# Scores of two batches in one product: block-diagonal keys laid out by DMA, one copy of q's diagonal refilled in halves

## The chip, the core and the metric

The kernel runs on one core of a Trainium2 chip. The metric is the device time of one execution in microseconds. A core has four engines that compute, each with an instruction queue of its own that runs in order: TensorE (PE, matrix products into PSUM), VectorE (DVE), ScalarE (ACT) and GpSimd (POOL). SyncE (SP) issues all the DMA transfers here. The engines meet at semaphores only.

## The reference

x and ctx are 32 batches of 64 channels by 512 positions, in float32. Eight heads of eight channels each attend to a window of 16 positions around their own. Then comes a feed-forward layer with 4-bit weights:

```python
q = Wq @ layernorm(x) + bq;  k = Wk @ ctx + bk;  v = Wv @ ctx + bv     # 64 x 64 each, per batch
# k, v padded by 8 at the left and 7 at the right; position t sees columns t .. t+15
dots[h, t, w] = sum_d q[h, d, t] * k[h, d, t + w] * 8 ** -0.5
out = softmax_w(dots) applied to v's window
x = x + Wo @ out + bo
x = x + (layernorm(x) @ dequantised_W).astype(float16) + bias
```

## The kernel before, in words

**Steps.** Four batches are worked at a time, so there are 8 steps (`STEPS`). They are two pairs (`PAIRS`, index `pr`) of two batches: the two batches of a pair lie on rows 0 to 63 and 64 to 127 of one tile. The 512 positions are cut into 32 blocks (`NU`) of 16 queries (`QB`), and each block sees 32 keys (`KB`). `TP` is 528, the padded length.

**Scores as a product with a diagonal.** One matrix product computes the scores of one block, for one batch and all eight heads. Its stationary operand is q's diagonal `q_diag`: 64 rows (channels) by 128 columns (8 heads by 16 queries), zero wherever a channel is not of the column's head. The moving operand is 64 rows by 32 keys. To keep accuracy, q and k are each split in two float16 numbers, a main part and a remainder ("rest"), and three of the four part products are added up. The diagonal is filled by DMA: `spread_q` (L317) issues eight transfers (one for each head) for each pair, into tiles that were zeroed once; `q_diag` is there twice, for even and odd steps, and so is `k_parts`, in which k's parts are used in place.

**Banks and slots.** A step has 8 slots. In slot s, a bank of scores s+1 is written by PE (`scores`, L880), 48 products: 8 blocks (an octet), two pairs, three part products, of one side only (batch 0 or 1 of the pairs, rows 0 to 63 or 64 to 127). Then DVE takes the maxima of 32 keys (`maxima`, L681), PE subtracts them with a product with minus the identity (`shift_scores`, L905), ACT takes exp into `probs` (`exp_bank`, L538) and writes the window's mask back into the bank for its next use (`window_bank`, L547). Three banks (`ps_s`) rotate. For each two banks DVE sums rows and inverts (L687), and POOL multiplies (L417).

**The lagged rest of the slot.** PE's order in a slot is written out by hand (L971): the values product of six slots ago (`values`, L926: 24 products of 128 rows by 64 columns per quad of blocks), the shift, the transposes of four slots ago (`turn_probs`, L912), the scores of the next slot, and then one or two pieces of other work: slots 0 to 2 the turn and the feed-forward of two steps ago (L958, L964), slots 2 to 5 the projections of q, k and v for the next step (L856, L864, L872), slots 5 and 6 the output projection of the step before (L944). In slot 7 the scores written are bank 0 of the next step. ACT copies out of PSUM (L501 to L585), DVE makes the remainder of the turned probabilities (L697), v's diagonals (`v_diagonals`, L668), the residual (L702), the moments (L652, L711) and the output (L722). Steps 2 and 3 and steps 4 and 5 are two rounds of one loop; the others are written out.

**The q and k path.** ACT writes q in float32 and as float16 main part (L501), POOL subtracts them to the remainder (L397); the same for k (L514, L406). When q's remainder of a pair is there, SP spreads it, in slots 4 and 5 (L336). The first bank of a step waits for both spreads and k's remainder (L883). The next q may be written over `q_parts` when the spread has landed, for which both ACT (L509) and POOL (L402) wait.

**SP's queue.** In a step: stores of two steps ago and the load of x (slots 2, 3), the spreads (slots 4, 5), the load of ctx (slot 5), the second load of x for the residual (slot 7). SP waits in order too: what stands behind a waiting transfer waits.

Of the kernel before, what the change touches and what calls it, by code (L numbers as in the profile page):

```python
# [101 lines left out]
def build(nc, x, ctx_in, wq, bq, wk, bk, wv, bv, wo, bo, qweight, qzeros, scales, g_idx, bias, out):  # L102
# [4 lines left out]
    with ExitStack() as es:  # L107
# [124 lines left out]
        q_spread = [sem(f"q_spread{i}") for i in range(PAIRS)]  # L232
# [30 lines left out]
        SPREAD = 16 * H  # L263

# [5 lines left out]
        def bank_of_probs(k):  # L270

            return probs[:, k // 2, :, k % 2:NB:2, :]

        def zeros_of_q(par, pr):
            return q_diag[par][:, pr, :, :, :].rearrange("p u h t -> p (u h t)").bitcast(F32)
# [15 lines left out]
        def _(sp):  # L291
# [25 lines left out]
            def spread_q(at, pr):  # L317
                sp.wait_ge(q_rest, at.after(2, pr))
                if pr == 0:
                    if at.k < 2:  # L320
                        sp.wait_ge(q_zeroed[at.k], 2)
                    else:
                        sp.wait_ge(scored, at.shift(-1).before(8))
# [49 lines left out]
            for pr in range(PAIRS):  # L373
                spread_q(Step(0, 0), pr)
# [7 lines left out]
        def _(pool):  # L382
# [14 lines left out]
            def rest_of_q(at, pr):  # L397

                pool.wait_ge(q_out, at.after(2, pr))
                if at.k > 0:  # L400

                    pool.wait_ge(q_spread[pr], at.before(SPREAD))  # L402
                pool.tensor_tensor(q_parts[:, pr, 1, :], q32[:, :], q_parts[:, pr, 0, :],  # L403
                                   ALU.subtract).then_inc(q_rest, 1)

            def rest_of_k(at, pr):  # L406
                pool.wait_ge(k_out, at.after(2, pr))
                real = slice(LEFT, LEFT + T)
# [637 lines left out]
```

## Time and profile before

| what | us |
|---|---|
| median of 3 runs | 383.37 (381.31 to 383.67) |
| the profiled execution, its own time | 383.84 |
| its span in the profile | 382.0 |
| PE busy | 319.2 |
| DVE busy | 297.8 |
| ACT busy | 275.7 |
| POOL busy | 167.8 |

The profile is one execution; its rows are in microseconds from the start of the span. PE products are pipelined, so the duration of a single one is longer than the distance between two. In square brackets a timeline row has the idle time of the engine just before it and what ended it.

### The profile page before, as it was taken

The numbers are of one execution on the slowest core, as the hardware profiler recorded it, in microseconds if no ns is written. First come the engines' busy times: TensorE is split into PE (matmuls) and PEld (weight loads), VectorE is DVE, ScalarE is ACT, GpSimd is POOL, SyncE is SP. The second block draws the span as 40 slices with busy tenths as digits, with TensorE's granted clock in tenths as the row PEclk, the third lists the DMA queues.
The fourth block names the chain that finished last, engine by engine and source line by source line (L and its number), as shares of the span: only waits on it lengthen the run. The fifth ranks groups of instructions, "written<-read, shape, count | busy, mean of one in ns | idle before, by whom it ended". The sixth has DMA issues, their size and how long they took to land.

```text
span 382.0 us, 12960 instructions
## 1 busy us (share of the span) xinstructions
PE 319.2 (84%) x5341; PEld 218.8 (57%) x5341; DVE 297.8 (78%) x498; ACT 275.7 (72%) x625; POOL 167.8 (44%) x123
## 2 busy tenths in 40 slices
PE   0846669889988998899599998899889989797934
PEld 0314235766675667666486667566756676664621
DVE  5227997998789978996849898988899789977433
ACT  3832445889788977897658959896889778558531
POOL 4490363367254715472435625571547154304000
PEclk9985566989999999999959999999999999689978
DMA  3563135313610454046402362246202610101101
GB/s 124 132 47 113 57 21 36 113 57 26 90 57 30 99 41 116 3 119 45 120 2 86 49 77 73 66 66 60 93 29 43 45 57 3 58 3 55 58 0 55
DMA packets 143956, 23.14 MB, mean 61 GB/s; under 512 B 135060, under 2 KB 135192, under 8 KB 143900
## 3 DMA queue, kind: packets, MB, share of 16 engines
q1 hardware_dynamic: 143900, 22.31, 30.4%
q8 instruction: 45, 0.74, 0.8%
q14 instruction: 11, 0.09, 0.1%
HBM read 13.91 MB, written 4.19 MB: 47 GB/s over the span
## 4 chain that ended last, share of the span: by engine, by line
PE 37%; DVE 34%; issue 12%; ACT 12%; SPq 2%; DMA 2%; POOL 0%; DVEq 0%; ACTq 0%; POOLq 0%
DVE v_diag L677 10%; PE ps_s L898 9%; PE ps_m L953 6%; PE ps_o L937 5%; DVE row_max L683 4%; PE ps_m L876 4%; PE ps_t L921 4%; DVE row_sum L689 3%; DVE pt L699 3%; DVE stats L638 3%; PE ps_m L967 3%; ACT att L570 3%; PE ps_m L870 2%; PE ps_s L908 2%; ACT pt L559 2%
## 5 line engine op out<-in xcount | busy, mean ns | idle before, releaser
L420 POOL TENSOR_TENSOR probs<-probs,inv_sum 128x1024 f32<-128x1024 f32 x32 | 61.3, 1914 | 76.8 <-DVE inv_sum L695 76.7
L898 PE MATMUL ps_s<-k_parts,q_diag 64*128 64x32 f16 x3072 | 88.5, 175 | 6.4 <-issue 6.4
L898 PEld LDWEIGHTS ps_s<-k_parts,q_diag 64*128 64x128 f16 x3072 | 82.1, 94 | 19.9 <-issue 19.9
L937 PEld LDWEIGHTS ps_o<-pt,v_diag 128*128 128x128 f16 x1536 | 53.8, 100 | 43.4 <-issue 30.0
L543 ACT ACTIVATE probs<-ps_s 128x512 f32<-128x512 f32 x64 | 38.3, 599 | 53.9 <-PE ps_s L908 53.7
L937 PE MATMUL ps_o<-pt,v_diag 128*128 128x64 f16 x1536 | 58.1, 196 | 16.6 <-DVE v_diag L677 6.8
L677 DVE TENSOR_SCALAR v_diag<-v_parts,batch_of_row 128x2048 f16<-128x2048 f16 x64 | 64.6, 1041 | 9.1 <-PE ps_o L937 9.0
L570 ACT ACTIVATE att<-ps_o 32x128 f32<-32x128 f32 x256 | 67.7, 265 | 5.3 <-PE ps_o L937 3.0
L683 DVE TENSOR_REDUCE row_max<-ps_s 128x16 bf16<-128x512 f32 x64 | 42.8, 670 | 22.0 <-PE ps_s L898 20.8
L414 POOL TENSOR_TENSOR v_parts<-vt,v_parts 128x1024 f16<-128x1024 f32 x16 | 36.8, 2301 | 42.9 <-ACT v_parts L535 42.9
L699 DVE TENSOR_TENSOR pt<-ps_t,pt 128x512 f16<-128x512 f32 x64 | 43.6, 682 | 12.8 <-ACT pt L559 12.7
L921 PE MATMUL ps_t<-ident,probs 128*128 128x128 f32 x256 | 41.5, 287 | 0.5 <-issue 0.5
L559 ACT ACTIVATE pt<-ps_t 128x512 f16<-128x512 f32 x64 | 38.2, 597 | 1.6
L393 POOL TENSOR_TENSOR rstd<-mean_var,minus_half 128x2 f32<-128x2 f32 x16 | 14.6, 911 | 56.3 <-DVE mean_var L650 56.3
L908 PE MATMUL ps_s<-row_max,minus_ident 128*128 128x512 bf16 x64 | 26.8, 418 | 14.9 <-DVE row_max L683 14.9
L689 DVE TENSOR_REDUCE row_sum<-probs 128x32 f32<-128x1024 f32 x32 | 38.6, 1207 | 0.0
L550 ACT ACTIVATE ps_s<-window 128x512 f32<-128x512 f32 x64 | 38.2, 596 | 0.1
L921 PEld LDWEIGHTS ps_t<-ident,probs 128*128 128x128 f32 x256 | 33.3, 149 | 4.8 <-issue 1.1
L953 PE MATMUL ps_m<-att,wo_t 128*128 128x512 f32 (+2 forms) x72 | 31.8, 568 | 1.2 <-ACT att L570 1.2
L967 PE MATMUL ps_m<-w_ffn,x2t 128*128 128x512 f16 x128 | 31.1, 388 | 1.1 <-DVE x2t L719 1.1
L403 POOL TENSOR_TENSOR q_parts<-q,q_parts 128x512 f16<-128x512 f32 x16 | 21.2, 1327 | 19.5 <-ACT q_parts L511 19.5
L666 DVE STREAM_TRANSPOSE vt<-v 128x1024 f32<-128x1024 f32 x16 | 19.7, 1234 | 10.6 <-ACT v L526 10.6
(88 smaller groups left out, 398.0 us busy)
## 6 DMA issues: line engine op xcount, KB each, us to landing
x_sb<-in_x SPq DMA_DIRECT2D x8, 512.0 KB, 3.6
c_sb<-in_ctx SPq DMA_DIRECT2D x8, 512.0 KB, 3.9
q_diag<-q_parts SPq DMA_DIRECT2D x128, 32.0 KB, 2.4
xr_sb<-in_x SPq DMA_DIRECT2D x8, 512.0 KB, 3.4
result<-x SPq DMA_DIRECT2D x16, 256.0 KB, 2.1
x<-in_L_ffn_qweight SPq DMA_DIRECT2D x4, 256.0 KB, 4.2
bias_sb<-in_L_ffn_bias SPq DMA_DIRECT2D x1, 128.0 KB
ff<-in_L_xattn_Wq SPq DMA_DIRECT2D x1, 32.0 KB
```

Source lines behind the costliest of these rows:

```text
L420: pool.tensor_tensor(src, src, inv_sum[:, o % 2, :].unsqueeze(2).broadcast_to([P, CELLS, KB]), ALU.mult).then_inc(normed, 1)
L559: act.activation(pt[:, q % 2, 0, :, :], ps_t[q % 2][:, :].rearrange("p (u c) -> p u c", c=P), ACT.Copy).then_inc(p_main, 1)
L570: op = act.activation(*of_head(at, q, h), ACT.Copy)
L677: op = dve.tensor_scalar(v_diag[:, :, blocks, :, b, :], src, batch_of_row[:, b:b + 1], None, ALU.mult)
L683: dve.tensor_reduce(row_max[:, k % S_BANKS, :], ps_s[k % S_BANKS][:, :].rearrange("p (c w) -> p c w", w=KB), AX.X, ALU.max).then_inc(maxed, 1)
L689: dve.tensor_reduce(row_sum[:, o % 2, :], probs[:, o, :, :, :].rearrange("p u b w -> p (u b) w"), AX.X, ALU.add).then_inc(summed, 1)
L699: dve.tensor_tensor(pt[:, q % 2, 1, :, :], ps_t[q % 2][:, :].rearrange("p (u c) -> p u c", c=P), pt[:, q % 2, 0, :, :], ALU.subtract).then ...
L898: last = pe.matmul(bank[:, cell:cell + KB], q_diag[at.par][rows, pr, qp * NU + blk, :, :] .rearrange("p h t -> p (h t)"), k_parts[at.par][ ...
L921: last = pe.transpose(ps_t[q % 2][:, j * P:(j + 1) * P], probs[:, q // 2, 4 * (q % 2) + j, :, :].rearrange("p b w -> p (b w)"), ident[:, :])
L937: last = pe.matmul(ps_o[:, cell:cell + 64], v_diag[:, vp * 2 + half, 4 * q + j, :, :, :] .rearrange("p h b c -> p (h b c)"), pt[:, q % 2, ...
L953: last = pe.matmul(ps_m[pr][:, quads[0] * 64:(quads[-1] + 1) * 64], wo_t[:, 2 * pr + half, :], att[at.par][:, some, half, :], start=half = ...
L967: last = pe.matmul(ps_m[pr][:, :], x2t[:, pr, n * P:(n + 1) * P], w_ffn[:, n % KC, :], start=n == 0, stop=n == 2 * KC - 1)
```

## The change

One product now computes the scores of a block for both batches of a pair. Its stationary operand is 128 rows by 128 columns: q's diagonal of both batches, as it lay before. The moving operand is 128 rows by 64 columns, block diagonal: rows 0 to 63 have keys in the first 32 columns and zeros in the others, rows 64 to 127 the other way round. `k_diag` holds these keys, twice (for even and odd steps), with zeros written once. A bank is then 4 blocks of all four batches, 24 products; there are as many banks as before, of the same size, and `probs` is filled in one run of 512.

The keys come into `k_diag` by four DMA transfers a step (`spread_k`: pair by batch, 64 rows by two parts by 512 positions, 128 KB each) out of a single `k_parts`. `q_diag` is there once, in two halves of 16 blocks. A half is refilled when the banks that read it (0 to 3, 4 to 7) have been scored, in eight transfers of 32 KB as before. SP does this in slot 5 (k of pair 0, then the first half of q), slot 6 (k of pair 1, then the load of ctx) and slot 7 (the residual's load, then the second half of q, which waits for bank 7 of the running step). PE waits for k and for the first half at bank 0, and for the second half at bank 4. ACT waits for both halves of q before it writes q's pair 0, and for k's transfers before it writes k's main part of pair 0. POOL no longer waits for the spread.

```diff
-        q_parts = sb("q_parts", [P, PAIRS, 2, T], F16)
-        k_parts = [sb(f"k_parts{i}", [P, 2, PAIRS, TP], F16) for i in range(2)]
-        q_diag = [sb(f"q_diag{i}", [P, PAIRS, 2 * NU, H, QB], F16) for i in range(2)]
+        q_parts = sb("q_parts", [P, 2, PAIRS, 2, T // 2], F16)
+        k_parts = sb("k_parts", [P, 2, PAIRS, T], F16)
+        k_diag = [sb(f"k_diag{i}", [P, PAIRS, 2, 2, TP], F16) for i in range(2)]
+        q_diag = sb("q_diag", [P, 2, PAIRS * 2 * NU // 2, H, QB], F16)
...
         def bank_of_probs(k):
-            return probs[:, k // 2, :, k % 2:NB:2, :]
+            return probs[:, k // 2, 4 * (k % 2):4 * (k % 2) + 4, :, :].rearrange("p u b w -> p (u b w)")
...
+            def spread_q(at, half):
+                sp.wait_ge(q_rest, at.after(2, 1))
+                if at.k == 0:
+                    sp.wait_ge(q_zeroed[half], 1)
+                else:
+                    sp.wait_ge(scored, at.shift(-1).after(8, 4 * half + 3))
                 for h in range(H):
-                    sp.dma_start(q_diag[at.par][h:P:H, pr, :, h, :],
-                                 q_parts[h:P:H, pr, :, :].rearrange("p a (u t) -> p (a u) t", t=QB)
-                                 ).then_inc(q_spread[pr], 16)
+                    sp.dma_start(q_diag[h:P:H, half, :, h, :],
+                                 q_parts[h:P:H, half, :, :, :].rearrange("p q a (u t) -> p (q a u) t", t=QB)
+                                 ).then_inc(q_spread[half], 16)
+
+            def spread_k(at, pr):
+                sp.wait_ge(k_rest, at.after(2, pr))
+                if at.k < 2:
+                    sp.wait_ge(k_zeroed, at.k + 1)
+                else:
+                    sp.wait_ge(scored, at.shift(-1).before(8))
+                for b in range(2):
+                    rows = slice(b * C, (b + 1) * C)
+                    sp.dma_start(k_diag[at.par][rows, pr, b, :, LEFT:LEFT + T], k_parts[rows, :, pr, :]
+                                 ).then_inc(k_spread, 16)
...
-                    if nxt and s in (4, 5):
-                        spread_q(at.shift(1), s - 4)
-                    if nxt and more and s == 5:
+                    if nxt and s in (5, 6):
+                        spread_k(at.shift(1), s - 5)
+                    if nxt and s == 5:
+                        spread_q(at.shift(1), 0)
+                    if nxt and more and s == 6:
                         load_c(at.shift(2))
                     if cur and s == 7:
                         load_residual(at)
+                    if nxt and s == 7:
+                        spread_q(at.shift(1), 1)
...
             for pr in range(PAIRS):
-                spread_q(Step(0, 0), pr)
+                spread_k(Step(0, 0), pr)
+            for half in range(2):
+                spread_q(Step(0, 0), half)
             load(Step(0, 1))
...
             def rest_of_q(at, pr):
-                if at.k > 0:
-                    pool.wait_ge(q_spread[pr], at.before(SPREAD))
...
-            pool.memset(zeros_of_q(0, 1), 0.0).then_inc(q_zeroed[0], 1)
+            pool.memset(zeros_of_k(0), 0.0).then_inc(k_zeroed, 1)
...
-            for pr in range(PAIRS):
-                pool.memset(zeros_of_q(1, pr), 0.0).then_inc(q_zeroed[1], 1)
+            pool.memset(zeros_of_q(1), 0.0).then_inc(q_zeroed[1], 1)
+            pool.memset(zeros_of_k(1), 0.0).then_inc(k_zeroed, 1)
...
             def scores(at, k):
-                octet, side = k // 2, k % 2
                 if k == 0:
-                    for pr in range(PAIRS):
-                        pe.wait_ge(q_spread[pr], at.after(SPREAD, SPREAD - 1))
-                    pe.wait_ge(k_rest, at.after(2, 1))
+                    pe.wait_ge(k_spread, at.before(K_SPREAD) + K_SPREAD)
+                if k in (0, 4):
+                    pe.wait_ge(q_spread[k // 4], at.before(SPREAD) + SPREAD)
...
-                rows = slice(side * 64, side * 64 + 64)
-                for u in range(OCT):
+                for u in range(4):
+                    blk = 4 * k + u
                     for pr in range(PAIRS):
-                        blk = octet * OCT + u
-                        cell = (u * PAIRS + pr) * KB
+                        cell = (u * PAIRS + pr) * 2 * KB
                         for qp, kp in ((0, 0), (0, 1), (1, 0)):
-                            last = pe.matmul(bank[:, cell:cell + KB],
-                                             q_diag[at.par][rows, pr, qp * NU + blk, :, :]
+                            last = pe.matmul(bank[:, cell:cell + 2 * KB].rearrange("p (b w) -> p b w", b=2),
+                                             q_diag[:, k // 4, (pr * 2 + qp) * NU // 2 + blk % (NU // 2), :, :]
                                              .rearrange("p h t -> p (h t)"),
-                                             k_parts[at.par][rows, kp, pr, blk * QB:blk * QB + KB],
+                                             k_diag[at.par][:, pr, :, kp, blk * QB:blk * QB + KB],
```

## Rows read from the trace of the kernel before

**Rows 1.** The page, part 1: busy time, share of span, instructions, per engine.

```profile
PE 319.2 (84%) x5341; PEld 218.8 (57%) x5341; DVE 297.8 (78%) x498; ACT 275.7 (72%) x625; POOL 167.8 (44%) x123
```

**Rows 2.** Stretches: length, busy PE, PEld, DVE, ACT, POOL, clock, DMA share, GB/s.

```profile
154.88:199.60 44.72, 38.43 (x620) 27.23 (x616) 35.27 (x59) 33.70 (x76) 19.78 (x14) 0.90 0.32 61
...
238.61:277.92 39.31, 36.61 (x669) 25.86 (x666) 34.19 (x58) 33.51 (x77) 19.78 (x14) 1.00 0.37 69
```

**Rows 3.** The chain that ended last: its summary by line, then pieces (start, us, what).

```profile
DVE v_diag L677 10%; PE ps_s L898 9%; PE ps_m L953 6%; PE ps_o L937 5%; DVE row_max L683 4%; PE ps_m L876 4%; PE ps_t L921 4%; DVE row_sum L689 3%; DVE pt L699 3%; DVE stats L638 3%; PE ps_m L967 3%; ACT att L570 3%; PE ps_m L870 2%; PE ps_s L908 2%; ACT pt L559 2%
...
252.29 0.69 DVE row_max L683
...
253.85 1.30 PE ps_s L898 x48
...
264.25 1.30 PE ps_s L898 x48
...
267.46 0.70 PE ps_o L937 x24
```

**Rows 4.** DVE's timeline: start, us, line, operation, [idle before, releaser].

```profile
38.43 1.29 DVE L638 BATCH_NORM_STATS2 stats<-x_sb 128x6 f32<-128x512 f32 x2
...
260.01 0.69 DVE L683 TENSOR_REDUCE row_max<-ps_s 128x16 bf16<-128x512 f32 x1 [0.71 <-PE ps_s L898]
260.62 0.68 DVE L699 TENSOR_TENSOR pt<-ps_t,pt 128x512 f16<-128x512 f32 x1
...
262.99 0.75 DVE L708 SCALAR_TENSOR_TENSOR x<-ps_m,biases,xr_sb 128x512 f32<-128x512 f32 x1 [0.54 <-issue]
```

**Rows 5.** ACT's timeline in the same step.

```profile
242.10 1.52 ACT L450 ACTIVATE xn<-x_sb,shift,rstd 128x512 f32<-128x512 f32 x2 [0.94 <-POOL shift L395]
...
258.27 0.60 ACT L543 ACTIVATE probs<-ps_s 128x512 f32<-128x512 f32 x1 [0.18 <-PE ps_s L908]
...
259.89 0.60 ACT L559 ACTIVATE pt<-ps_t 128x512 f16<-128x512 f32 x1
```

**Rows 6.** PE's timeline: the loop's edge, two waits of the steady step, step 7.

```profile
190.48 1.46 PE L937 MATMUL ps_o<-pt,v_diag 128*128 128x64 f16 x24 [4.08 <-issue]
...
193.80 1.46 PE L898 MATMUL ps_s<-k_parts,q_diag 64*128 64x32 f16 x48
...
241.81 0.87 PE L937 MATMUL ps_o<-pt,v_diag 128*128 128x64 f16 x24 [1.28 <-DVE v_diag L677]
...
268.75 1.37 PE L898 MATMUL ps_s<-k_parts,q_diag 64*128 64x32 f16 x48
...
271.50 0.39 PE L908 MATMUL ps_s<-row_max,minus_ident 128*128 128x512 bf16 x1 [0.49 <-DVE row_max L683]
...
325.99 0.39 PE L908 MATMUL ps_s<-row_max,minus_ident 128*128 128x512 bf16 x1 [1.81 <-DVE row_max L683]
```

**Rows 7.** Stretches of 2 us behind those waits; the clock is third from the end.

```profile
198.00:200.00 2.00, 2.00 (x27) 1.48 (x25) 1.95 (x6) 1.08 (x4) 0.00 (x0) 0.50 0.00 0
...
242.00:244.00 2.00, 2.00 (x58) 1.81 (x55) 2.00 (x4) 1.90 (x3) 0.07 (x1) 1.00 0.00 0
...
328.00:330.00 2.00, 1.59 (x32) 1.39 (x28) 1.97 (x4) 1.09 (x2) 0.00 (x0) 0.50 0.00 0
```

**Rows 8.** SP's queue: the spreads of q at the start and in step 5.

```profile
16.40 11.22 SPq L325 DMA_DIRECT2D q_diag<-q_parts  x16
...
252.85 12.34 SPq L325 DMA_DIRECT2D q_diag<-q_parts  x16
```

**Rows 9.** POOL's timeline: k's remainders at the start and in step 5.

```profile
19.46 1.16 POOL L409 TENSOR_TENSOR k_parts<-k,k_parts 128x512 f16<-128x512 f32 x1
...
253.81 1.16 POOL L409 TENSOR_TENSOR k_parts<-k,k_parts 128x512 f16<-128x512 f32 x1
```

**Rows 10.** The page, part 6: DMA issues, KB each, median us from issue to landing.

```profile
x_sb<-in_x SPq DMA_DIRECT2D x8, 512.0 KB, 3.6
...
q_diag<-q_parts SPq DMA_DIRECT2D x128, 32.0 KB, 2.4
```

More of the change, by code:

```diff
@@ L231, in build @@
         q_zeroed = [sem(f"q_zeroed{i}") for i in range(2)]
-        q_spread = [sem(f"q_spread{i}") for i in range(PAIRS)]
+        q_spread = [sem(f"q_spread{i}") for i in range(2)]
+        k_zeroed = sem("k_zeroed")
+        k_spread = sem("k_spread")
         vt_ready = sem("vt_ready")
@@ L263, in build @@
         SPREAD = 16 * H
+        K_SPREAD = 16 * 2 * PAIRS
         def x_row(at, view):
@@ L270, in bank_of_probs, with zeros_of_q, zeros_of_k @@
         def bank_of_probs(k):
-            return probs[:, k // 2, :, k % 2:NB:2, :]
-        def zeros_of_q(par, pr):
-            return q_diag[par][:, pr, :, :, :].rearrange("p u h t -> p (u h t)").bitcast(F32)
+            return probs[:, k // 2, 4 * (k % 2):4 * (k % 2) + 4, :, :].rearrange("p u b w -> p (u b w)")
+        def zeros_of_q(half):
+            return q_diag[:, half, :, :, :].rearrange("p u h t -> p (u h t)").bitcast(F32)
+        def zeros_of_k(par):
+            return k_diag[par][:, :, :, :, :].rearrange("p q b a t -> p (q b a t)").bitcast(F32)
         def half_of_blocks(tile, part):
@@ L399, in rest_of_q @@
                 pool.wait_ge(q_out, at.after(2, pr))
[L400 to L404 removed]
+                pool.tensor_tensor(q_parts[:, :, pr, 1, :], q32[:, :].rearrange("p (f t) -> p f t", f=2),
+                                   q_parts[:, :, pr, 0, :], ALU.subtract).then_inc(q_rest, 1)
             def rest_of_k(at, pr):
                 pool.wait_ge(k_out, at.after(2, pr))
[L408 to L410 removed]
+                pool.tensor_tensor(k_parts[:, 1, pr, :], k32[:, :], k_parts[:, 0, pr, :],
+                                   ALU.subtract).then_inc(k_rest, 1)
             def rest_of_v(at, part):
@@ L506, in q_taken_out @@
                     act.wait_ge(q_rest, at.before(2) + pr)
-                if at.k > 0:
-                    act.wait_ge(q_spread[pr], at.before(SPREAD))
+                if at.k > 0 and pr == 0:
+                    for half in range(2):
+                        act.wait_ge(q_spread[half], at.before(SPREAD))
                 act.activation(q32[:, :], ps_m[0][:, :], ACT.Identity, bias=bq_sb[:, 0:1])
-                act.activation(q_parts[:, pr, 0, :], ps_m[0][:, :], ACT.Identity,
+                act.activation(q_parts[:, :, pr, 0, :], ps_m[0][:, :].rearrange("p (f t) -> p f t", f=2), ACT.Identity,
                                bias=bq_sb[:, 0:1]).then_inc(q_out, 1)
@@ L518, in k_taken_out @@
                 act.activation(k32[:, :], ps_m[1][:, :], ACT.Identity, bias=bk_sb[:, 0:1])
-                act.activation(k_parts[at.par][:, 0, pr, LEFT:LEFT + T], ps_m[1][:, :], ACT.Identity,
+                if at.k > 0 and pr == 0:
+                    act.wait_ge(k_spread, at.before(K_SPREAD))
+                act.activation(k_parts[:, 0, pr, :], ps_m[1][:, :], ACT.Identity,
                                bias=bk_sb[:, 0:1]).then_inc(k_out, 1)
@@ L543, in exp_bank @@
                 act.activation(bank_of_probs(k),
-                               ps_s[k % S_BANKS][:, :].rearrange("p (u q w) -> p u q w", q=PAIRS, w=KB),
-                               ACT.Exp, scale=float(HD) ** -0.5).then_inc(exped, 1)
+                               ps_s[k % S_BANKS][:, :], ACT.Exp, scale=float(HD) ** -0.5).then_inc(exped, 1)
             def window_bank(at, k):
@@ L815, in _ @@
             for edge in (slice(0, LEFT), slice(LEFT + T, TP)):
-                in_order(consts, *(dve.memset(k_parts[par][:, :, :, edge], 0.0) for par in range(2)),
-                         dve.memset(v32[:, :, edge], 0.0))
+                in_order(consts, dve.memset(v32[:, :, edge], 0.0))
             in_order(consts_ready, dve.tensor_tensor(window[:, :], before, beyond, ALU.add))
```

11 lines of the change are left out of this document (1 added, 10 removed).

## The prediction

> **What bounds the kernel now.** I read the page's part 1 first [rows 1]: the tensor engine (PE) is busy 84% of the span, VectorE (DVE) 78%, ScalarE (ACT) 72%. No engine is full, so the question is which one ends each stretch. The table by stretches [rows 2] gives a steady step of 39.3 us, in which PE is busy 36.6 us, DVE 34.2, ACT 33.5. So PE has only 2.7 us of air a step, but DVE has only 5.1: whatever PE gives up beyond 5.1 us a step cannot be gained.
>
> The page "Perfetto Trace Analysis" of the Trainium skill (section "Identifying the Most-Contended Engine") says that matmul busy time is a poor measure, and weight load busy time a better one. By PE's 84% the scores would be worth 56 banks (64 less step 0's eight) times 0.60 us (below), 33.6 us, and the end would be 350 us; by the 57% of the weight loads DVE is the fullest engine and little of that arrives. The rows below side with the rule, though not because PE is idle.
>
> The chain that ended last [rows 3] shows why. Its summary puts 9% on the scores (L898) and 10% on v's diagonals on DVE (L677). In time order, the chain of one step runs on DVE up to the maxima that end at 252.98 us, then on PE from there to 268.16 (the end of the values products), then on ACT and DVE again. Three banks of scores lie on the PE part, each 1.30 us (the first and the last stand in the rows). Elsewhere in the step DVE or ACT is full and PE is waiting for them: in the PE timeline [rows 6] the waits of this step are 1.28 us for v's diagonals at 241.81 and 0.49 for the maxima at 271.50, with two more of under half a microsecond each.
>
> **The change part by part.**
>
> *Scores.* A bank goes from 48 products of 64 rows and 32 columns, 1.30 us or 27 ns each [rows 3], to 24 products of 128 rows and 64 columns. The trace has this shape: the values product (L937), 24 times in 0.70 us, 29 ns each [rows 3]. So a bank falls to 0.70 us, a saving of 0.60. At half the clock the gain is gone: 48 scores took 1.46 us at 193.80, 24 values products took 1.46 at 190.48 [rows 6]. Step 0 and the stretches at half clock therefore give nothing. Bounds: 0.44 to 0.60 a bank, the lower if the new bank takes 0.86 as the same 24 products do when waits are drawn into the group, as at 241.81; I take 0.60.
>
> *How much of it arrives.* I walk the step of 238.61 to 277.92. PE is released at 252.98 by DVE, at the same moment as before. With three banks at 0.70 it would be 0.60 ahead after the first, 1.20 after the second, 1.80 after the third. But ACT has run without a break from 242.10, where it waited for POOL, to 258.27, where it waited just 0.18 us for PE [rows 5]. So its copy of the turned probabilities at 259.89 can start only 0.18 earlier, at 259.71, and ends at 260.31. DVE's remainder (L699), now at 260.62 straight behind the maxima [rows 4], then starts at 260.31: 0.31 gained. Behind it DVE turns v and then waits 0.54 us for the output projection, up to 262.99 [rows 4]; PE delivers that 1.2 us earlier, so the wait goes. From there DVE is full. 0.31 + 0.54 = 0.85 us a step. What is late next is the ring DVE, POOL, ACT, DVE, in which PE does not occur. Bounds: 0 (if that ring already sets the period) and 1.80 (if all three banks count).
>
> *Steps.* Steps 1, 2, 4, 5, 6 and 7 at 0.85 make 5.1 us (1 and 7 differ in what runs beside the scores; I take the same). Step 3 ends at the loop's back edge, where PE stood 4.08 us for nothing that the profile shows, up to 190.48 [rows 6], and everybody waited for PE. There PE's lead counts up to its full size: three banks plus the bank just before the edge, 2.4 us, less what DVE takes back. Between 0.85 and 2.4 I take 1.7. Sum: 6.8 us.
>
> *DMA and SP queue.* In the loop SP issues 16 transfers of q in 12.34 us, 0.77 each [rows 8]; they land 2.4 us later [rows 10]. Now four transfers of k join them (128 KB each in runs of 1 KB), two of them ahead of q's first half. Nothing in the trace has just this form; an issue has cost 0.7 to 0.8 us, and I take 0.77 as an upper value and half of it as the lower. POOL ends k's first remainder at 254.97 [rows 9]; from there 12 issues take up to 9.2 us, to 264.2, and the last lands at 266.6. PE asks for the next step's first bank at 268.75 [rows 6], in the new order 1.8 us earlier, at 266.95. That is only 0.35 us of reserve, but the bank's maxima are taken only after DVE has worked off its queue: PE waits for them at 271.50 [rows 6], so some 2 us more are covered. Cost 0; without cover, 1 us of lateness is 1 us a step. The second half of q waits for the last bank of scores of the running step. Queued behind it on SP are only the next step's stores and loads, a quarter of a step later; its eight transfers need 8 × 0.77 + 2.4 = 8.6 us, and PE wants them in slot 3 of the next step, over 15 us on. Cost 0. POOL's wait for the spread is dropped, and ACT now waits for both halves and for k: all landed by the middle of slot 0, three slots before ACT asks.
>
> *Start.* k's second remainder ends at 20.62 [rows 9]. Two issues of k and eight of q at 0.70 (16 took 11.22 us [rows 8]) reach 27.6; before, the sixteenth issue ended at 27.62. So the first scores start when they did: 0, between −1 and +1 us. The next step's x is issued behind q's second half, at 33.2 instead of 27.7, and lands 3.6 us after its issue [rows 10], by about 37.5; DVE takes it at 38.43 [rows 4]. Hidden, with 1 us of reserve.
>
> *The rest.* exp writes 512 values in one run instead of sixteen; its row takes 0.60 us now [rows 5], the same as the copy out of PSUM of the same size and one run at 259.89, so 0. POOL and ACT write q and k in two pieces of 256 or one of 512: 0. The zero fills change places before the first scores, while DMA is awaited: 0.
>
> The profiled execution took 383.84 us, 0.47 more than the median of 383.37; its span is 382.0. 383.84 − 6.8 = 377.0, and 376.6 put beside the median. I say **377 us**.
>
> **The rivals.**
>
> *All PE time counts on the chain.* If ACT and DVE use PE's lead better than my walk, each step gains its 1.80 us: 7 × 1.8 = 12.6, so 371 us. For it: those three rows of 1.30 do lie on the chain. Against: ACT's unbroken run in rows 5. Chance 0.17.
>
> *The ring hides it.* If the 0.54 us wait returns somewhere else, say by the v diagonals falling more under POOL's writes, a step gains 0 to 0.3, and the edge 1: 381 to 383 us. For it: DVE is full for the first half of the step. Chance 0.22.
>
> *The clock falls (the slower side).* Time that PE saves in stretches where it waits for DVE becomes idle time. PE's wait at 271.50 grows from 0.49 to 0.49 + 2.4 − 0.85, about 2.0 us; that at 241.81 from 1.28 to 1.9 [rows 6]. In step 7 PE stood 1.81 us up to 325.99, and its clock was 1.2 GHz in the stretch behind it; so it was after the 4.08 us [rows 6, 7]. Behind the 1.28 us it was at 2.4. What one fall costs: the step with the edge took 44.72 us instead of 39.31 [rows 2], 5.4 more, of which 4.08 − 0.49 = 3.6 is the standstill itself; 1.8 is left for the slow clock. If it fell in six steps: 377.0 + 6 × 1.8 = 388 us. Slower than before from four falls on. Against it: the clock is at 2.4 GHz behind each 1.28 us wait of the steady steps [rows 7], and a wait of 2 us is not far from that. Chance 0.13.
> The page "TensorE: Matmul & The Clock Gate" of the Trainium skill (Part 1) has the half rate as the idle state, which activity lifts. By that rule longer waits speak for this rival; the trace agrees at 1.81 us and not at 1.28.
>
> *The transfers come late.* If k's transfers cost far more than q's, the first bank of each step comes late. Every microsecond beyond the 2 covered costs 6 in all: 3 us late gives 383. SP's run of 12.34 us without a break speaks for it, the reserve above against it. Chance 0.05.
>
> The forecast keeps 0.43.
>
> **How the numbers follow.** A measurement of this kernel can tell about 1% from no change: 379.5 and 387.2 us are the marks. Faster takes the forecast (0.43, less a little at its upper end) and the 371 case: 0.58. Slower takes most of the clock case and a little of the transfers: 0.12. The rest, 0.30, is within 1%: the ring case and the edges of the others. The range holds the 371 case and the ring case whole and leaves the outer part of the clock case out: 370 to 386. The likeliest case's own range is 374 to 380.
>
> **What would show it.** Right: banks of 24 scores in 0.70 us; a step of 38.4 us with PE busy about 32 and DVE still 34; PE's waits for maxima and v's diagonals at 1.7 to 2 us; DVE's wait of 0.54 before L708 gone; ACT's run up to slot 5 still unbroken. Wrong in size: a step under 37.8 (PE had been on the path throughout) or over 39. Wrong in sign: a granted clock of 0.5 inside steps 2, 4, 5 and 6, which show none now, or PE waiting for DMA ahead of the first scores of a step. A bank of 24 scores over 0.9 us at full clock would break the first term of the sum.

## The result, and the profile after

The changed kernel takes 369.98 us (median of 4 runs, 368.34 to 371.43) against 383.12 (381.31 to 383.67) before: ratio 0.967 [0.963, 0.971], 13.1 us faster. The forecast was 377.0, about half of that; the result lies 0.02 us under the low end of the range. The profiled run took 371.43 us with a span of 369.6, so the two profiled runs are 12.4 us apart.

The page of the kernel after, part 1, and its steady step among the stretches (columns as in [rows 2]; the step runs from one step's first statistics on DVE to the next's):

```profile
PE 280.8 (76%) x3805; PEld 191.4 (52%) x3805; DVE 293.3 (79%) x494; ACT 274.6 (74%) x625; POOL 167.6 (45%) x123
...
230.93:268.79 37.86, 31.69 (x474) 22.07 (x473) 33.45 (x57) 33.15 (x77) 20.28 (x14) 1.00 0.45 85
```

Against [rows 1, 2]: PE gave up 38 us of busy time, a third of which shows in the span. PE is now less busy than DVE. The step went from 39.23 us to 37.86, with PE 4.9 us less busy; the stretch of 39.31 us in [rows 2] ends 0.08 us past the next step's first statistics, which stand here in DVE's timeline of the kernel before:

```profile
277.84 1.27 DVE L638 BATCH_NORM_STATS2 stats<-x_sb 128x6 f32<-128x512 f32 x2
```

Where PE's time went is plain in the groups by line. First two groups of the kernel before (line, operation, shape, count, then busy us and mean ns, then the idle time just before them and its releasers):

```profile
L898 PE MATMUL ps_s<-k_parts,q_diag 64*128 64x32 f16 x3072 | 88.5, 175 | 6.4 <-issue 6.4
...
L908 PE MATMUL ps_s<-row_max,minus_ident 128*128 128x512 bf16 x64 | 26.8, 418 | 14.9 <-DVE row_max L683 14.9
```

and the same two after:

```profile
L917 PE MATMUL ps_s<-k_diag,q_diag 128*128 128x64 f16 x1536 | 60.7, 200 | 8.0 <-DMA q_diag<-q_parts 6.3 <-DMA k_diag<-k_parts 1.7
...
L927 PE MATMUL ps_s<-row_max,minus_ident 128*128 128x512 bf16 x64 | 26.2, 409 | 27.8 <-DVE row_max L705 27.3
```

The scores fell by 27.8 us; 12.4 us of that came back as longer waits for DVE's maxima.

One bank, in PE's timeline of the kernel before (turn of the probabilities, scores, what follows):

```profile
253.25 0.60 PE L921 MATMUL ps_t<-ident,probs 128*128 128x128 f32 x4
253.78 1.37 PE L898 MATMUL ps_s<-k_parts,q_diag 64*128 64x32 f16 x48
255.08 1.12 PE L870 MATMUL ps_m<-c_sb,wk_t 128*128 128x512 f32 x2
```

and after, with the waits that answer to [rows 6]:

```profile
234.14 0.87 PE L956 MATMUL ps_o<-pt,v_diag 128*128 128x64 f16 x24 [1.76 <-DVE v_diag L699]
...
245.58 0.60 PE L940 MATMUL ps_t<-ident,probs 128*128 128x128 f32 x4
246.02 0.86 PE L917 MATMUL ps_s<-k_diag,q_diag 128*128 128x64 f16 x24
246.72 1.10 PE L891 MATMUL ps_m<-c_sb,wk_t 128*128 128x512 f32 x2
...
259.09 0.86 PE L917 MATMUL ps_s<-k_diag,q_diag 128*128 128x64 f16 x24
262.69 0.39 PE L927 MATMUL ps_s<-row_max,minus_ident 128*128 128x512 bf16 x1 [1.24 <-DVE row_max L705]
```

From scores to the next operation it is 1.30 us before and 0.70 after, as forecast. But from the start of the turn to that operation it is 1.83 before and 1.14 after: 0.69 less, since the turn too is followed by the scores 0.09 us sooner (0.53 against 0.44). The waits that were to grow to 1.9 and 2.0 us are 1.76 and 1.24. The scores at 259.09 wait for no DMA; after the first bank, k was late once in this profile, by 1.74 us just before the edge.

DVE after [rows 4]:

```profile
252.46 0.69 DVE L721 TENSOR_TENSOR pt<-ps_t,pt 128x512 f16<-128x512 f32 x1 [0.74 <-ACT pt L581]
253.06 1.23 DVE L688 STREAM_TRANSPOSE vt<-v 128x1024 f32<-128x1024 f32 x1
254.22 0.71 DVE L730 SCALAR_TENSOR_TENSOR x<-ps_m,biases,xr_sb 128x512 f32<-128x512 f32 x1
```

and ACT [rows 5]:

```profile
249.66 0.70 ACT L549 ACTIVATE v<-ps_m,biases 128x512 f32<-128x512 f32 x1
250.23 0.61 ACT L566 ACTIVATE probs<-ps_s 128x512 f32<-128x512 f32 x1
...
251.83 0.60 ACT L581 ACTIVATE pt<-ps_t 128x512 f16<-128x512 f32 x1
...
261.99 1.52 ACT L469 ACTIVATE x<-x,shift,rstd 128x512 f32<-128x512 f32 x2 [0.43 <-POOL shift L418]
```

The two steps start 7.68 us apart (238.61 and 230.93), so 7.68 is added to a time of after to lay it beside one of before. DVE's wait of 0.54 us before the residual is gone, and ACT's run is unbroken, both as forecast; ACT's x at 261.99 now waits for POOL. In the kernel before, x ran straight behind ACT's other work, and that behind an exp that waited for PE:

```profile
268.42 0.60 ACT L543 ACTIVATE probs<-ps_s 128x512 f32<-128x512 f32 x1 [1.86 <-PE ps_s L908]
...
271.04 1.51 ACT L450 ACTIVATE x<-x,shift,rstd 128x512 f32<-128x512 f32 x2
```

The spans, step by step, in us:

| part | forecast gain | measured |
|---|---|---|
| start, up to the first statistics | 0 | −0.44 |
| step 0 | 0 | 2.10 |
| step 1 | 0.85 | 0.67 |
| steps 2, 5, 6 | 2.55 | 1.37 + 1.37 + 1.38 |
| steps 3 and 4, with the loop's edge | 2.55 | 3.98 |
| step 7 and what follows | 0.85 | 1.98 |
| sum | 6.8 | 12.4 |

These are two single profiles. The step with the loop's edge varies most: it took 43.55 us before, 41.89 in this profile of the changed kernel and 39.64 in its next one.

### The profile page after: what moved, and what is told of

It reads as the page before. It is cut to its first block, busy times and chain, and to the rows that moved or that the text cites. A ratio compares the mean times of both kernels' runs of the same rounds, so it can differ in the third digit from the quotient of the medians.

```text
span 369.6 us, 9944 instructions
## 1 busy us (share of the span) xinstructions
PE 280.8 (76%) x3805; PEld 191.4 (52%) x3805; DVE 293.3 (79%) x494; ACT 274.6 (74%) x625; POOL 167.6 (45%) x123
## 4 chain that ended last, share of the span: by engine, by line
DVE 34%; ACT 22%; issue 19%; PE 13%; POOL 6%; SPq 3%; DMA 1%; ACTq 0%; POOLq 0%; DVEq 0%
DVE v_diag L699 8%; ACT att L592 5%; DVE row_sum L711 4%; DVE row_max L705 4%; ACT pt L581 3%; PE ps_m L972 3%; ACT probs L566 3%; DVE x L730 3%; DVE stats L660 3%; POOL rstd L416 3%; DVE pt L721 3%; PE ps_m L986 2%; POOL probs L439 2%; ACT v_parts L558 2%; DVE vt L688 2%
## 5 line engine op out<-in xcount | busy, mean ns | idle before, releaser
L956 PEld LDWEIGHTS ps_o<-pt,v_diag 128*128 128x128 f16 x1536 | 52.6, 99 | 53.9 <-issue 42.7
L956 PE MATMUL ps_o<-pt,v_diag 128*128 128x64 f16 x1536 | 56.8, 195 | 26.7 <-ACT att L592 12.7
L917 PE MATMUL ps_s<-k_diag,q_diag 128*128 128x64 f16 x1536 | 60.7, 200 | 8.0 <-DMA q_diag<-q_parts 6.3
L699 DVE TENSOR_SCALAR v_diag<-v_parts,batch_of_row 128x2048 f16<-128x2048 f16 x64 | 62.4, 1007 | 5.0 <-PE ps_o L956 4.9
L917 PEld LDWEIGHTS ps_s<-k_diag,q_diag 128*128 128x128 f16 x1536 | 58.8, 103 | 10.3 <-issue 9.5
L433 POOL TENSOR_TENSOR v_parts<-vt,v_parts 128x1024 f16<-128x1024 f32 x16 | 37.6, 2347 | 40.2 <-ACT v_parts L558 40.2
L705 DVE TENSOR_REDUCE row_max<-ps_s 128x16 bf16<-128x512 f32 x64 | 42.0, 656 | 14.2 <-PE ps_s L917 14.0
L927 PE MATMUL ps_s<-row_max,minus_ident 128*128 128x512 bf16 x64 | 26.2, 409 | 27.8 <-DVE row_max L705 27.3
L940 PE MATMUL ps_t<-ident,probs 128*128 128x128 f32 x256 | 40.0, 280 | 0.0
L940 PEld LDWEIGHTS ps_t<-ident,probs 128*128 128x128 f32 x256 | 32.2, 145 | 3.7 <-issue 0.5
```

The lines of the kernel that those rows point to most:

```text
L699: op = dve.tensor_scalar(v_diag[:, :, blocks, :, b, :], src, batch_of_row[:, b:b + 1], None, ALU.mult)
L705: dve.tensor_reduce(row_max[:, k % S_BANKS, :], ps_s[k % S_BANKS][:, :].rearrange("p (c w) -> p c w", w=KB), AX.X, ALU.max).then_inc(maxed, 1)
L917: last = pe.matmul(bank[:, cell:cell + 2 * KB].rearrange("p (b w) -> p b w", b=2), q_diag[:, k // 4, (pr * 2 + qp) * NU // 2 + blk % (NU / ...
L940: last = pe.transpose(ps_t[q % 2][:, j * P:(j + 1) * P], probs[:, q // 2, 4 * (q % 2) + j, :, :].rearrange("p b w -> p (b w)"), ident[:, :])
L956: last = pe.matmul(ps_o[:, cell:cell + 64], v_diag[:, vp * 2 + half, 4 * q + j, :, :, :] .rearrange("p h b c -> p (h b c)"), pt[:, q % 2, ...
```

## The experiments

Three questions were open. Which of the two things that happened to the scores (128 rows, half as many products) pays, and do the new data paths? Which banks pay? And what sets the step now?

**The changed kernel again**, beside the first experiments.

> The changed kernel once more, as the reference for the three others. Theory A (PE time in banks 5 to 7, which lie behind DVE's release in slot 4, is what reached the end; the rest came from shorter stretches at half clock in step 0, step 7 and at the loop's edge) and theory B (other parts of the change bring a share: exp in one run, POOL without its wait, half the PE instructions) both expect 368 to 372 us. Theory A also expects steady steps of 37.9 us again, while step 0 and step 7 may differ by 2 us from the first profile, with the time at half clock.

369.8 us (367.91 to 372.05), ratio 0.969 [0.961, 0.976]. Its profile holds an unplanned test of the clock. PE's row, then three stretches: 2 us behind its wait, a steady step, and 2 us inside that step:

```profile
106.14 0.39 PE L927 MATMUL ps_s<-row_max,minus_ident 128*128 128x512 bf16 x1 [1.32 <-DVE row_max L705]
...
107.00:109.00 2.00, 2.00 (x29) 1.94 (x28) 1.56 (x3) 1.98 (x5) 1.03 (x1) 0.50 0.65 50
...
112.23:150.08 37.85, 32.86 (x474) 23.50 (x472) 33.52 (x58) 33.17 (x77) 20.29 (x14) 0.95 0.45 86
...
145.00:147.00 2.00, 2.00 (x29) 1.94 (x29) 1.26 (x3) 1.97 (x6) 1.18 (x1) 0.50 0.67 47
```

Behind the wait of 1.32 us the clock stood at 1.2 GHz for 3.4 us, and so it did again at 145 us (0.50 is the half rate). The step with that second fall took 37.85 us, as long as those without one (37.86 after). So the clock rival came true in part, and a fall in this stretch cost nothing: PE has slack there. Elsewhere one was not free. With the long banks 5 to 7 (below), the steady step with a fall took 38.89 us, those without 38.71 and 38.73. In the second profile of the kernel before, behind a fall at 129.6 us, DVE waited for late scores:

```profile
136.15 0.69 DVE L683 TENSOR_REDUCE row_max<-ps_s 128x16 bf16<-128x512 f32 x1 [0.97 <-PE ps_s L898]
```

**48 products again, of 128 rows.** The data layout stays; each product takes one of the two batches, 32 columns. The rows of the other batch hold zeros, so nothing else changes.

```
-                            last = pe.matmul(bank[:, cell:cell + 2 * KB].rearrange("p (b w) -> p b w", b=2),
...
-                                             k_diag[at.par][:, pr, :, kp, blk * QB:blk * QB + KB],
...
+                            for b in ((0, 1) if True else (None,)):
+                                sides = slice(0, 2) if b is None else slice(b, b + 1)
+                                wide = 2 if b is None else 1
+                                at_cell = cell + (b or 0) * KB
+                                last = pe.matmul(bank[:, at_cell:at_cell + wide * KB]
...
+                                                 k_diag[at.par][:, pr, sides, kp, blk * QB:blk * QB + KB],
```

> The changed kernel in all but the number of products: each bank is again 48 products, of 128 rows and 32 columns (one batch's keys at a time), so 1.30 us of PE. Theory A: the steady step goes back to 39.2 us and the time to 381 to 385 us. Theory B: what the layouts, POOL's dropped wait and exp in one run bring stays; the time is below 379 and the step below 38.7 us.

377.28 us (376.9 to 377.73), ratio 0.986 [0.980, 0.992]; against the changed kernel beside it, 7.5 us slower. The same kernel once more:

> The 48 products of 128 rows once more, for a second profile. If the stretches at half clock go with the rows of the products: about 24 to 31 us at 1.2 GHz before the end of step 0 and 7 behind the loop's edge, as in the other profiles with 128 rows. If they are chance: anything from 24 to 34, and 7 or 10. The steady step is 38.7 us in either case.

It gave 378.65 us and a step of 38.73. So of the 12.5 us between the changed kernel and the runs of the kernel before beside it, 7.5 go with the number of products, and 5.0 were there with as many products as before. Theory A's 39.2 us and 381 us are out; theory B's figures were met but for 0.02 us of the step, though not for its reason, as the next run shows. The bank in PE's timeline, and the steady step:

```profile
249.80 0.60 PE L945 MATMUL ps_t<-ident,probs 128*128 128x128 f32 x4
250.23 1.36 PE L921 MATMUL ps_s<-k_diag,q_diag 128*128 128x32 f16 x48
251.44 1.10 PE L891 MATMUL ps_m<-c_sb,wk_t 128*128 128x512 f32 x2
...
235.15:273.87 38.72, 35.11 (x665) 25.83 (x664) 34.35 (x57) 33.29 (x77) 19.80 (x14) 1.00 0.46 86
```

48 products of 128 rows take 1.21 us, 25.2 ns each; the 48 of 64 rows take 1.30, 27.1 ns each. Turn to next operation: 1.64, against 1.83 before and 1.14 after.

**64 rows again.** The other half: what the change did to DMA and POOL stays, but the scores are taken from one half of the rows at a time, one side a bank, as before, and exp fills `probs` in sixteen runs again.

```
-            return probs[:, k // 2, 4 * (k % 2):4 * (k % 2) + 4, :, :].rearrange("p u b w -> p (u b w)")
+            return probs[:, k // 2, :, k % 2:NB:2, :]
...
+                octet, side = k // 2, k % 2
+                rows = slice(side * 64, side * 64 + 64)
...
-                                             q_diag[:, k // 4, (pr * 2 + qp) * NU // 2 + blk % (NU // 2), :, :]
+                                             q_diag[rows, k // 4, (pr * 2 + qp) * NU // 2 + blk % (NU // 2), :, :]
...
-                                             k_diag[at.par][:, pr, :, kp, blk * QB:blk * QB + KB],
+                                             k_diag[at.par][rows, pr, side, kp, blk * QB:blk * QB + KB],
```

> The changed kernel's data paths (keys by DMA, one diagonal in halves, POOL without its wait) with the products of before: 48 of 64 rows and 32 columns a bank, one side a bank, and exp in sixteen runs as before. Theory D (products of 64 rows cost more than their count: 27 ns against 25, about 0.10 us at each change between 64 and 128 rows, and they bring the clock back later): the step is 39.2 us and the time 381 to 384 us, as before the change. Theory B (the data paths bring the 5 us that the 48 products of 128 rows kept): 376 to 378 us and a step of 38.7.

383.35 us over 10 runs (381.72 to 386.45), ratio 1.002 [0.999, 1.005]. And once more:

> The 48 products of 64 rows once more. If the stretches go with the rows: 34 us at 1.2 GHz before the end of step 0 and 10 behind the loop's edge, as in the three profiles with 64 rows so far. If they are chance: as in the run beside it. The steady step is 39.2 us in either case.

382.78 us, a step of 39.27. Turn, scores and next operation, and the step:

```profile
254.82 0.60 PE L942 MATMUL ps_t<-ident,probs 128*128 128x128 f32 x4
255.36 1.37 PE L919 MATMUL ps_s<-k_diag,q_diag 64*128 64x32 f16 x48
256.66 1.12 PE L891 MATMUL ps_m<-c_sb,wk_t 128*128 128x512 f32 x2
...
240.18:279.41 39.23, 36.57 (x668) 25.86 (x664) 34.08 (x57) 33.41 (x77) 19.77 (x14) 1.00 0.43 83
```

1.84 us a bank and a step of 39.23: the kernel before, in both. So the single diagonal, the dropped wait on POOL and k by DMA together bring nothing and cost nothing that these runs can tell. Exp in one run was not taken by itself; its rows took 0.60 us in the mean in one run (after) and in sixteen (here, before), so no gain is to be seen there either. What is left is the shape of the scores: about 6.1 us (383.35 − 377.28) from 64 to 128 rows, about 7.5 us from half the count.

**Which banks.** 48 products only in banks 5 to 7, then only in banks 0 to 4.

```
-                            for b in ((0, 1) if True else (None,)):
+                            for b in ((0, 1) if k >= 5 else (None,)):
```

(Against the kernel with 48 products in all banks. None stands for both batches in one product; the second kernel has `k < 5`.)

> 48 products in banks 5, 6 and 7 of each step, 24 in banks 0 to 4. Theory A: these three banks carry the whole gain of a steady step, so the step is 39.2 us again and the time 378 to 382 us (7 steps at 1.37 us is 9.6 us over the changed kernel). Rival C (every bank counts alike): three eighths of 13 us, 5 us over it, 375 us.

> 48 products in banks 0 to 4, 24 in banks 5 to 7. Theory A: PE waits for DVE or ACT behind these banks in any case, the steady step stays at 37.9 us, and the time is 370 to 373 us (bank 0 lies before the loop's edge and may cost 0.6 there). Rival C: five eighths of 13 us, 8 us over the changed kernel, 378 us.

375.51 us (374.51 to 376.93) and 370.85 (370.01 to 372.56). Their steady steps, first with the long banks 5 to 7:

```profile
232.19:270.90 38.71, 33.07 (x546) 23.49 (x545) 34.17 (x57) 33.21 (x77) 19.77 (x14) 1.00 0.44 83
```

then with the long banks 0 to 4:

```profile
230.36:268.24 37.88, 33.74 (x593) 24.38 (x592) 33.60 (x57) 33.19 (x77) 20.28 (x14) 1.00 0.44 86
```

The first has the step of all 48 (38.72), the second that of the changed kernel (37.86), though PE is 0.7 us busier in the second than in the first. The three banks that the chain showed [rows 3] are the three that count. The 375.51 lies under the 378 to 382 that was expected, since the step went back to 38.71 and not to 39.2, some 0.5 us less in each of seven steps, for 48 products of 128 rows cost less than 48 of 64. Banks 0 to 4 are worth some 1 to 1.8 us of the end (370.85 − 369.8, 377.28 − 375.51), outside the steady steps.

**k twice.** Each transfer of k is sent a second time, into a tile that nobody reads, ahead of the real one.

```
+                    sp.dma_start(k_spare[rows, pr, :, :], k_parts[rows, :, pr, :]).then_inc(k_spread, 16)
```

> The changed kernel with each of k's transfers doubled by one of the same size into a spare tile, so four more issues of 0.65 us a step on SP ahead of PE's first bank. The last of k then lands 2.6 us later. By the first profile it now lands just when PE asks for it (issue ends 256.77, PE starts 259.09), and PE's next wait for DVE is 1.24 us. If only that is covered: 1 to 1.4 us a step, 7 to 10 us, 376 to 380. If the 2 us of the prediction are covered: 0 to 0.6 a step, 370 to 374.

376.27 us (375.5 to 377.83), ratio 0.982 [0.977, 0.988]. The first bank of an earlier step in PE's timeline, then SP's dearest issue of a later step, its first bank, and that step:

```profile
145.14 0.87 PE L919 MATMUL ps_s<-k_diag,q_diag 128*128 128x64 f16 x24 [2.29 <-DMA k_diag<-k_parts]
...
261.27 1.89 SPq L345 DMA_DIRECT2D k_diag<-k_parts  x1
...
266.33 1.36 PE L919 MATMUL ps_s<-k_diag,q_diag 128*128 128x64 f16 x24 [3.42 <-DMA k_diag<-k_parts]
...
234.61:273.89 39.28, 32.56 (x473) 23.21 (x472) 33.72 (x58) 33.23 (x77) 20.33 (x14) 0.96 0.49 96
```

In three steps the first bank waited 1.65, 2.29 and 2.19 us for k, and these steps took 37.35, 37.83 and 37.85 us, as in the changed kernel. In the step shown last PE stood 3.42 us, its scores ran at 1.2 GHz (1.36 us), and the step is 1.42 longer than 37.86. So some 2 us of lateness are covered by the wait for the maxima, as the forecast had it. The time of 376 us, which was expected for a smaller cover, comes from elsewhere: of the 5.6 us between the spans of this profile and the first one of the changed kernel, 1.2 lie ahead of the first statistics and 2.5 in the step with the loop's edge. The rival of the late transfers had its threshold about right. In the second profile of the changed kernel k came 1.79 us late in a steady step, and that step took 37.84 us.

**What sets the step now.** In the changed kernel a pair of v's diagonals on DVE took 3.40 us at 240.23, against 1.40 for other pairs. Beside it POOL multiplies `probs` and makes q's remainder:

```profile
239.62 1.91 POOL L439 TENSOR_TENSOR probs<-probs,inv_sum 128x1024 f32<-128x1024 f32 x1
240.23 3.40 DVE L699 TENSOR_SCALAR v_diag<-v_parts,batch_of_row 128x2048 f16<-128x2048 f16 x2
241.49 1.60 POOL L423 TENSOR_TENSOR q_parts<-q,q_parts 128x512 f16<-128x512 f32 x1
```

This pair was moved from slot 3 to slot 5.

```
-                    if cur and s in (2, 3):
-                        v_diagonals(at, 0, (range(0, 2), range(2, NB))[s - 2])
+                    if cur and s in (2, 5):
+                        v_diagonals(at, 0, (range(0, 2), range(2, NB))[s // 5])
```

> The changed kernel with one pair of v's diagonals moved from slot 3 to slot 5 on DVE. In slot 3 the pair runs beside POOL's writes and takes 3.4 us where other pairs take 1.4; it lies on the chain, while DVE has 2.2 us of waits in slots 5 and 6. If the ring DVE, POOL, ACT, DVE sets the step, as the first profile of the change reads: 1 to 2 us a step less, 357 to 364 us. If DVE's load is only moved (POOL's normalising and k's remainder slow the pair in slot 5 too, and values wait for the diagonals): within 2 us of 370.

370.89 us (370.18 to 371.76), ratio 0.969 [0.965, 0.973]: no gain. The operations that took the place beside POOL became slow instead, and the step stayed:

```profile
240.28 1.58 DVE L746 TENSOR_TENSOR ff<-ff,bias_sb 128x512 f16<-128x512 f16 x1
...
248.17 0.69 DVE L721 TENSOR_TENSOR pt<-ps_t,pt 128x512 f16<-128x512 f32 x1 [1.49 <-ACT pt L581]
...
230.98:268.82 37.84, 33.24 (x473) 23.61 (x472) 34.46 (x57) 33.15 (x77) 19.83 (x14) 0.95 0.44 85
```

That operation on the output takes 0.41 us elsewhere. DVE's maxima of slot 4 came 1.3 us earlier, but its pt of slot 5 waited 1.49 us for ACT and ran at the same place in the step (17.19 us after its start, 17.21 in the changed kernel). As these rows read, ACT's run holds the step there. So a piece of that run was moved to POOL (the main part of half of v, as a product with ones), alone and together with the move above.

```
-                    if cur and s in (0, 2):
-                        main_of_v(at, s // 2)
+                    if cur and s == 0:
+                        main_of_v(at, 0)
...
+                    if cur and s == 2:
+                        main_of_v(at, 1)
```

> The changed kernel with one piece of ACT's unbroken run taken off: v's float16 main part for the second half of the blocks (1.04 us on ACT in slot 2) is made by POOL, which waits for 2.58 us there. If ACT's run from norm_x in slot 2 to its copy of the turned probabilities in slot 5 sets the step: up to 0.9 us a step less, 364 to 368 us, unless DVE, which feeds the same slots and shares time with POOL's writes, is then as late. If DVE sets it: 369 to 373.

> The same move and the pair of v's diagonals in slot 5 instead of 3, so that both ACT and DVE have less to do between slot 2 and slot 5. If the two together hold the step: 0.8 to 1.5 us a step less than the changed kernel, 360 to 366 us. If the delay only moves, with POOL's longer work slowing DVE elsewhere: 368 to 374.

386.55 us (384.11 to 388.23) and 386.5 (383.61 to 388.52): slower than the kernel before, 1.008 [1.004, 1.012] and 1.009 [1.005, 1.013]. In the second, POOL's extra write, DVE's pair beside it, and the step:

```profile
240.79 1.89 POOL L438 TENSOR_TENSOR v_parts<-vt,ones 128x1024 f16<-128x1024 f32 x1
...
241.64 4.13 DVE L711 TENSOR_SCALAR v_diag<-v_parts,batch_of_row 128x2048 f16<-128x2048 f16 x2
...
237.38:277.99 40.61, 34.13 (x473) 24.66 (x472) 36.96 (x57) 32.55 (x76) 21.49 (x15) 0.92 0.41 80
```

ACT got 0.6 us lighter and DVE 3.5 us heavier: the pair beside POOL's two writes of v_parts (the second runs from 242.76 to 245.22) took 4.13 us. Both runs missed their expectations, and with DVE so much heavier they do not test whether ACT's run held the step; that stays a reading. No version beat the changed kernel.

**Step 0 and the clock.** The forecast gave nothing to step 0, and it lost 2.1 us. The kernel before was run once more for the clock alone.

> The kernel before once more, for a second profile. If its stretches at half clock are a matter of chance, they differ from the first profile (27, 7, 3.4, 10.2 at the loop's edge, 10.2 in step 7) by several us in step 0, at the edge or in step 7. If they follow from the products of 64 rows, the edge and step 7 show 10.2 us each again, where all four kernels with products of 128 rows showed 6.8 and 3.4.

388.02 us in this one run. The stretch from 20 to 70 us, which holds most of step 0, in five profiles (the clock is third from the end). Before:

```profile
20.00:70.00 50.00, 34.56 (x489) 18.52 (x487) 38.65 (x61) 22.02 (x38) 22.27 (x13) 0.66 0.42 67
```

64 rows on the new data paths:

```profile
20.00:70.00 50.00, 34.59 (x489) 18.56 (x487) 38.64 (x61) 21.94 (x38) 20.54 (x13) 0.66 0.46 82
```

48 products of 128 rows:

```profile
20.00:70.00 50.00, 33.67 (x492) 18.80 (x491) 39.63 (x63) 22.12 (x38) 21.77 (x14) 0.73 0.44 77
```

After:

```profile
20.00:70.00 50.00, 31.35 (x312) 17.41 (x311) 40.14 (x64) 22.60 (x39) 22.53 (x14) 0.76 0.45 80
```

After, the second profile:

```profile
20.00:70.00 50.00, 31.24 (x324) 18.64 (x322) 41.19 (x65) 23.48 (x43) 22.33 (x13) 0.69 0.46 86
```

In all four profiles with 64-row scores (two kernels, two profiles each) PE spent 34 to 38 us at 1.2 GHz by the end of step 0, and 10.2 at the loop's edge. With 128 rows it was 24 to 31 us in nine of ten profiles and 34 in the tenth, that of both moves; at the edge 6.8 in seven, 3.4 in one, and 10.2 in two, the second profile of the 48 products and that of the doubled k. The middle of step 7 shows no such order: the kernel before had 10.2 us there in one profile and 6.8 in the other, where 10.2 was expected, and 64 rows on the new data paths 3.4. So the time at 1.2 GHz tends to go with the rows of a product, but does not follow from them alone. Nor does it set step 0: the changed kernel had 24 us of it in one profile and 31 in the other, and step 0 took 37.05 us in both. What does part the two forms in all fourteen profiles is the length of step 0: 39.0 to 39.15 us with 64 rows, 37.05 to 38.5 with 128. Why stays open, since no run changed the rows and held PE's pattern of work and waiting the same.

## Why the prediction was half right

**What failed: two terms of the sum were too small, and one that was set to zero was not.** The direction held, and in the steady steps the mechanism and the place.

*How much arrives* (0.31 + 0.54 = 0.85 us a step): 1.37 in steps 2, 5 and 6: 1.6 of the 5.6 us that the sum missed lie in these three steps, against 2.1 in step 0. The walk followed the right chain and stopped at each of its four stations too early.
- exp of slot 5 starts 0.36 us sooner (258.27 before, 250.23 + 7.68 = 257.91 after). The 0.18 of idle time in [rows 5] was taken as the limit, but ACT's operations overlap: in the rows of after, exp starts 0.57 us behind a v of 0.70. Behind the v at 257.40 it could have started at 257.97; the other 0.06 us v itself came sooner. An idle time counted from the end of the operation before understates what a start can gain.
- DVE's remainder pt gains 0.48 (260.62 to 260.14), not 0.31, for that reason.
- The residual gains 1.09 (262.99 to 261.90), not 0.85: the 0.54 wait went as forecast, and the residual starts 0.07 us before the end of the transpose ahead of it.
- Behind it the lead was said to stay, as DVE is full. It grew to 1.37 at x (271.04 to 269.67): before, x stood behind ACT's own copies, which stood behind the banks of scores on PE; now it waits 0.43 us for POOL. That is the ring DVE, POOL, ACT that the forecast named as next; it is met 0.5 us later than the walk said.

*Scores* (0.60 a bank at full clock): 0.69, turn to next operation, so 2.07 instead of 1.80 over three banks. The forecast priced the products by their count. The 48-product run shows that going from 64 to 128 rows saves 0.20 of a bank's 1.84 by itself (0.11 at the turn, 0.09 in the products), and half the count 0.50 more. Of the 0.50 × 3 = 1.50 us, 0.86 arrive in the step (38.72 − 37.86); of the 0.20 × 3 = 0.60, 0.51 (39.23 − 38.72). The trace of before had the 0.53 us from turn to scores, but no scores of 128 rows to set against it.
The page "TensorEngine Tiling (Array Packing)" of the Trainium skill (section "Key Properties") says that a change of the tiling mode drains TensorE; the scores of 64 rows between operations of 128 are such a change, and the change takes it away. The forecast did not weigh it. The 0.11 us at the turn agree with it; that a drain is what costs it is not shown by these runs.

*"Step 0 and the stretches at half clock give nothing"*: step 0 gave 2.10 in this profile (0.5 to 2.1 over all with 128 rows), steps 3 and 4 with the edge 1.4 more than their term, and step 7 with what follows 1.1 more. The rows behind the claim were right, 48 short products and 24 long ones both take 1.46 us at 1.2 GHz. What failed is the step from there to the whole stretch, that it would take as long as before. At the edge a part is to be seen: before, the 10.2 us at 1.2 GHz lasted until 200.55, into step 4, which took 40.18 us instead of 39.23; after, 6.8 us ended before step 4 began. For step 0 and step 7 the cause stays open.

*Steps*: the sum over seven steps was the right form. Step 1 gave less (0.67), steps 3 and 4 more (3.98 against 2.55). The 1.7 for step 3 met 1.66 in this profile (43.55 − 41.89), which is luck: with the next one it is 3.91.

*DMA and SP queue*: right. No first bank of a steady step waited for k in the first profile, one did in the second and cost nothing, and the doubled transfers bear out the cover of 2 us. *The rest*: right, as the 64-row run shows: all of it but exp, whose rows kept their 0.60 us, is worth 0.2% within [−0.1%, 0.5%]. *Start*: within its ±1 (0.44 later).

The **rivals**. "All PE time counts" came out nearest, 371 us, and that is luck: it gave each of seven steps 1.80 us and nothing to step 0. Of the three banks' 2.07 us, 1.37 arrived in steps 2, 5 and 6, two thirds; step 0, the edge and step 7 made up the number. The forecast had named a step under 37.8 as its sign; the step is 37.86. "The ring hides it" is out: the ring is met, but behind 1.37 us of gain. The clock did fall to 1.2 GHz behind some longer waits, as that rival had it, at 1.32 us in the repeated run; behind the 1.76 us at 234.14 it did not. The page "TensorE: Matmul & The Clock Gate" of the Trainium skill (Part 1) has the half rate as the idle state; the trace agrees at 1.32 us and not at 1.76. The price of 1.8 us a fall was wrong. The 44.72 us that it was taken from reach to 199.60, past the first statistics of the next step at 198.43; steps 3 and 4 together lost 5.3 us, so 1.7 are left for the clock. But that is for 10.2 us at 1.2 GHz where all wait for PE; the falls inside the steps lasted 3.4 us, where PE waits for others, and cost 0 in the steady steps of the changed kernel.

The rule of "Perfetto Trace Analysis" of the Trainium skill (section "Identifying the Most-Contended Engine") held in sign: of 27.8 us of matmul time less, 12.4 us came back as waits for the maxima.

## What to carry to other kernels

Walk the lead of a sped-up engine along the chain station by station, and at each take the start of an operation, not the idle time before it, as what can move; then ask once more what held each later station, since a lead that is partly lost at one engine can come back at the next. Price products by their place as well as by their shape: where short-row products stand between full-row ones, read the spacing at the change from both neighbours. A cost that is taken where everybody waits for an engine (the loop's edge) is no price for stretches where that engine waits. And look at a second profile of the same kernel before a part of the sum is called explained: the edge's step differed by 2.25 us between two of them.

## What the runs showed of the hardware that was not expected

- 48 products of 64 rows among operations of 128 rows took 0.20 us more per bank than 48 of 128 rows with half of them zeros (1.84 against 1.64); doing twice the arithmetic was faster, by 6.1 us over the kernel.
- DVE's pair of f16 diagonals took 1.40 us away from POOL's long operations, 3.40 beside its multiply of `probs` and q's remainder, and 4.13 beside two writes of v_parts; a 512-wide f16 sum took 1.58 instead of 0.41 in the place of the 3.40.
- With the doubled traffic single transfers took SP up to 1.89 us to issue into k_diag and 2.29 into the spare tile, against 0.65 apiece in the changed kernel (1.30 for two at 247.32).
